# A transformer block on 8 cores: small turns move from the score-maximum bank to the score banks, products are reordered in even halves, and two units share one accumulator of values

## The chip, the cores and the metric

The kernel runs on all 8 cores of one Trainium2 chip. Each core computes its own share of the batch and nothing is exchanged. The metric is device microseconds of the slowest core. Each core has TensorE (PE), VectorE (DVE), ScalarE (ACT), GpSimd (POOL) and SyncE (SP), which here only issues DMAs.

## What is computed

```python
xn = layernorm(x)                        # x: 32 x 256 x 128, so 4 sequences of 256 tokens a core
q, k = rope(xn @ Wq.T + bq), rope(xn @ Wk.T + bk);  v = xn @ Wv.T + bv     # 16 heads of 8
attn = softmax(q @ k.T / sqrt(8));       a = (attn @ v) @ Wo.T + bo
scores = sigmoid(xn @ Wr.T)              # 32 experts, grouped top-4 routing, weights w scaled by 2.5
expert_e = (silu(xn @ gate_e.T) * (xn @ up_e.T)) @ down_e.T                # 64 wide, plus one shared of 128
out = x + a + sum_e(w_e * expert_e) + shared
```

## The kernel before

All matrices that matter are held in two fp32r pieces, so a product of 512 columns is three matmuls (L427, L428, L429).

The work is an order written out by hand, one loop over steps s = -2 to 39 on every engine. Attention goes by *halves*: a unit u is one sequence and four of its heads, and each of its two halves is two heads. There are 16 units and 32 halves. In step s TensorE runs `attention(s)`: for half s it multiplies queries by keys into banks 2 and 3, from which VectorE takes the maximum over keys (`maxima`, L951). For half s-3 it computes the scores again, transposed, with the maxima subtracted, into banks 4 and 5, the *score banks*, from which ScalarE takes the exponential (`exponentials`, L686, into the tile PT). In an odd half the unit is complete: `turn_max` (L539) transposes the maxima, and VectorE subtracts them from the queries (`shift_queries`, L956).

Experts go two by two, as *m* = 0 to 33 (17 for each 512 tokens: the shared one and 16 pairs). From step 3 on, step s has m = s-1: `gate(m)` and `up(m)` on TensorE, and `down(m-3)`. Between them stand ScalarE's tanh (L700), VectorE's `gated` (L986, which frees the bank of the gate) and `times_up` (L992, which frees the bank of up), the multiplication by the router's weights (`weighted`, L797 on GpSimd, L1001 on VectorE for the last one), and the split into two pieces (ScalarE L708, then `rest_h`: GpSimd L801, VectorE L1007 for the last two). `down` waits for `rest_h` of its m.

`values(u)` (L532) multiplies the exponentials by the values, in every even step from 4, `VLAG` steps behind. Two units make an output of 512 columns: ScalarE copies it out (`keep_out`, L693), TensorE transposes it in four pieces (`turn_out`, L546), VectorE divides by the sums (`divide`, L962 and L965). After every two such outputs it is turned back (L551), projected by Wo (L556) and added to x (L981). The experts' sum is turned (L562) and added as well. These are the *small turns*: "w" (router weights), "out", "back", "wo", "y".

Every small turn, and the turn of the maxima, is written to bank 2, where also the products for the maxima go. So `turn` waits for `maxima(s)` of its own step, and `attention` waits until all turns of earlier steps have been read:

```python
wait(pe, mx_used, min(s + 1, HALVES))      # turn: the maxima of this step have been taken
...
wait(pe, mx_used, s)                       # attention
wait(pe, misc_used, max([misc[use] + 1 for use in misc if step_of[use] < s], default=0))
```

The second routing pass (`route(1, part)`, ten parts on VectorE) stands in steps 3 to 12. SyncE issues its DMAs in order: spills and reloads of the queries and keys, the third chunk of expert weights in step 8, which waits until GpSimd has split expert 10 (L776, in that step), and `spread`, which fetches router weights for two pairs into the tile WB for `weighted`.

## Time and profile before

| | |
|---|---|
| median of 3 runs | 219.85 us (219.32 to 220.07) |
| profiled execution, its own time | 218.58 us |
| its span, slowest core (core 6) | 217.0 us |
| spans of the 8 cores | 212.2 to 217.0 us |
| busy, core 6 | PE 164.6, DVE 141.1, POOL 119.2, ACT 97.7 us |
| first product for the maxima starts | 50.82 us into the span |

The span runs from the first to the last instruction. Its own time is 1.58 us more, which lies around the span. Times below are microseconds from the start of the span of core 6. Matmuls overlap, so a matmul's duration is longer than the distance to the next one; distances between starts are what counts.

### The profile page before, as it was taken

Reading aid. Unit: us, or ns where it says so; the run is one execution under the profiler, and the core shown is the slowest. Engines: PE = TensorE matmul, PEld = TensorE weight load, DVE = VectorE, ACT = ScalarE, POOL = GpSimd, SP = SyncE. Lnnn points to the kernel's source line nnn. Section 1 sums busy time; section 2 is a strip of 40 time slices with the busy share of each in tenths; the row PEclk is TensorE's granted clock in tenths of the full one; section 3 lists DMA queues with packets and bytes.
Section 4 is the critical chain, followed back from the end, with each engine's and each line's share of the span. In section 5 each row is a group of like instructions: output and inputs, shape, how many; then the busy total and the mean of one; then the engine's idle time right before and its main releaser. Section 6 shows DMA issues by size and latency. Waiting matters only on the chain.

```text
span 217.0 us, 3952 instructions; the slowest of 8 cores (212.2 to 217.0 us)
## 1 busy us (share of the span) xinstructions
PE 164.6 (76%) x1066; PEld 109.0 (50%) x1066; DVE 141.1 (65%) x310; ACT 97.7 (45%) x154; POOL 119.2 (55%) x96
## 2 busy tenths in 40 slices
PE   0079794536568977969499979989969999999853
PEld 0067583435445445545255545555546565566532
DVE  3464999712368598797977376776666876754622
ACT  0155650220044466535246754664735375475610
POOL 8725292820414687564497864644854458467400
PEclk9999969885975899988969999999999999999975
DMA  4962022423920325289670404302140440440001
GB/s 102 243 186 110 5 75 102 150 86 109 210 56 34 109 95 168 80 247 194 153 197 18 97 15 97 96 5 59 38 124 2 104 114 5 100 94 3 2 3 48
DMA packets 13829, 20.25 MB, mean 93 GB/s; under 512 B 1456, under 2 KB 6704, under 8 KB 13808
## 3 DMA queue, kind: packets, MB, share of 16 engines
q1 hardware_dynamic: 12992, 19.37, 33.5%
q10 hardware_dynamic: 816, 0.63, 1.3%
q8 instruction: 10, 0.16, 0.3%
q14 instruction: 11, 0.09, 0.2%
HBM read 16.19 MB, written 3.80 MB: 92 GB/s over the span
## 4 chain that ended last, share of the span: by engine, by line
PE 39%; DMA 17%; DVE 16%; issue 11%; SPq 9%; POOL 3%; ACT 2%; DVEq 0%; ACTq 0%; POOLq 0%
PE psum L427 8%; DVE MX L951 7%; DMA woT<-wo_w 7%; PE psum L532 6%; DMA spill<-qk 6%; PE psum L429 6%; PE psum L428 6%; DVE chain L986 4%; PE psum L510 4%; SPq L343 3%; PE psum L539 3%; DMA WB<-wide 3%; PE psum L423 2%; PE psum L546 2%; DVE chain L992 1%
## 5 line engine op out<-in xcount | busy, mean ns | idle before, releaser
L797 POOL TENSOR_TENSOR chain<-chain,WB 128x512 f32<-128x512 f32 x31 | 39.8, 1283 | 53.6 <-DVE chain L992 35.2
L686 ACT ACTIVATE PT<-psum 128x1024 f32<-128x1024 f32 x32 | 32.8, 1024 | 50.0 <-PE psum L517 50.0
L951 DVE TENSOR_REDUCE MX<-psum 128x4 f32<-128x1024 f32 x32 | 39.1, 1223 | 22.8 <-PE psum L510 22.8
L427 PE MATMUL psum<-xs,wm 128*128 128x512 f32 x68 | 34.0, 500 | 9.4 <-DVE chain L986 6.8
L801 POOL TENSOR_TENSOR h<-chain,h 128x512 fp32r<-128x512 f32 x32 | 41.1, 1285 | 0.0
L708 ACT ACTIVATE h<-chain 128x512 fp32r<-128x512 f32 x34 | 21.4, 629 | 16.0 <-POOL chain L797 14.2
L992 DVE SCALAR_TENSOR_TENSOR chain<-chain,psum 128x512 f32<-128x512 f32 x34 | 23.4, 687 | 7.9 <-PE psum L429 5.1
L428 PE MATMUL psum<-xs,wm 128*128 128x512 f32 x68 | 28.5, 418 | 0.0
L429 PE MATMUL psum<-xs,wm 128*128 128x512 f32 x68 | 28.4, 418 | 0.0
L986 DVE SCALAR_TENSOR_TENSOR chain<-chain,psum 128x512 f32<-128x512 f32 x34 | 23.1, 681 | 6.3 <-ACT chain L700 5.4
L510 PE MATMUL psum<-KS,QS 24*128 24x256 f32 x128 | 17.1, 344 | 11.3 <-DMA QS<-spill 5.3
L423 PE MATMUL psum<-tab 128*128 128x128 f32 x88 | 15.7, 352 | 11.4 <-DMA tab<-table 11.4
L510 PEld LDWEIGHTS psum<-KS,QS 24*128 24x128 f32 x128 | 10.7, 198 | 24.1 <-issue 24.0
L423 PEld LDWEIGHTS psum<-tab 128*128 128x128 f32 x88 | 15.4, 267 | 12.1 <-issue 11.6
L700 ACT ACTIVATE chain<-psum 128x512 f32<-128x512 f32 x34 | 20.2, 594 | 2.6 <-PE psum L429 2.5
L427 PEld LDWEIGHTS psum<-xs,wm 128*128 128x128 f32 x68 | 13.4, 197 | 15.7 <-issue 11.9
L532 PE MATMUL psum<-PT,V 128*32 128x256 f32 x256 | 18.9, 417 | 0.0
L776 POOL TENSOR_TENSOR wm<-stage,wm 128x384 fp32r<-128x384 f32 x12 | 12.1, 1008 | 11.8 <-ACT wm L640 11.4
L427 PE MATMUL psum<-h,wm 128*128 128x512 f32 x34 | 14.6, 429 | 4.8 <-POOL h L801 2.7
L956 DVE TENSOR_TENSOR QS<-QS,psum 128x256 fp32r<-128x256 f32 x16 | 6.7, 421 | 15.9 <-PE psum L539 15.9
L517 PE MATMUL psum<-QS,KS 25*128 25x256 f32 x128 | 16.6, 337 | 0.0
L429 PEld LDWEIGHTS psum<-xs,wm 128*128 128x128 f32 x68 | 13.8, 202 | 3.3
(112 smaller groups left out, 253.9 us busy)
## 6 DMA issues: line engine op xcount, KB each, us to landing
WB<-wide SPq DMA_DIRECT2D x32, 256.0 KB, 4.4
spill<-qk SPq DMA_DIRECT2D x12, 256.0 KB
stage<-moe_w SPq DMA_DIRECT2D x2, 1152.0 KB, 12.4
KS<-spill SPq DMA_DIRECT2D x16, 96.0 KB
QS<-spill SPq DMA_DIRECT2D x16, 96.0 KB
WB<-moe_w SPq DMA_DIRECT2D x1, 960.0 KB, 12.8
y<-x_all SPq DMA_DIRECT2D x4, 128.0 KB, 1.9
tab<-table ACTq DMA_DIRECT2D x1, 352.0 KB, 9.7
```

The costliest lines, as they stand in the source:

```text
L423: pe.matmul(YB[:, 0:P], ident, ident, start=True, stop=True)
L427: pe.matmul(out, w1, x1, start=start, stop=False)
L428: pe.matmul(out, w2, x1, start=False, stop=False)
L429: return pe.matmul(out, w1, x2, start=False, stop=stop)
L510: last = pe.matmul(MXB[e][:, block * L:(block + 1) * L], QS[r:r + ROWS, u, block * P:(block + 1) * P], KS[r:r + ROWS, b, g, :], start=True ...
L532: last = pe.matmul(PVB[32 * j:32 * j + 32, (g % 2) * L:(g % 2 + 1) * L], V[:, b * QB + kb, GH * g + j, :], PT[:, j, kb * L:(kb + 1) * L], ...
L686: act.activation(PT[:, 2 * pair:2 * pair + 2, :], psum[:, 4:6, :], ACT.Exp, scale=1.0 / float(np.sqrt(np.float32(HD)))).then_inc(p_done, 1)
L797: pool.tensor_tensor(chain[:, m % CHAIN, :], chain[:, m % CHAIN, :], WB[:, w % WIDE_SLOTS, r % 2, :], ALU.mult).then_inc(c_done, 1)
L801: pool.tensor_tensor(h2[:, m % 2, :], chain[:, m % CHAIN, :], raw(h1[:, m % 2, :]), ALU.subtract).then_inc(h2_done, 1)
L951: v.tensor_reduce(columns[:, 2 * pair:2 * pair + 2, :, ROWS], psum[:, 2:4, :].rearrange("p e (q c) -> p e q c", q=QB), AX.X, ALU.max).then ...
L986: v.scalar_tensor_tensor(ch, ch, 1.0, GB[:, :], ALU.add, ALU.mult).then_inc(a_done, 1)
L992: v.scalar_tensor_tensor(ch, ch, 0.5, UB[:, :], ALU.mult, ALU.mult).then_inc(b_done, 1)
```

## The change

1. **Places.** The turn of the maxima stays in bank 2, in half of it, with semaphores of its own (`max_turned`, `shifted`). The small turns go into the score banks, in odd steps only; they wait for the exponential of their step (`p_done`) in place of the maxima. `attention` waits for their readers as before, and for `shifted`.
2. **Order on TensorE.** Odd step: attention, gate, down, turn of the maxima, small turns, up. Even step: gate, attention, down, up, values. Before, every step had attention, gate, down, first turn, up, further turns, values.
3. **Order on VectorE.** `gated` stands ahead of `shift_queries`. `times_up` of an odd step moves to the head of the next even step; that of an even step stands behind the turns. Routing stands behind them too.
4. **Order on ScalarE.** In even steps tanh stands ahead of the exponential.
5. **Values.** The zero-padded values have two layouts, so that the two units of an output accumulate in the same 256 columns, with columns 0 to 7 and 8 sums from the one, 16 to 24 from the other. The output is 256 columns, copied and turned at half the size (2 transposes for 4). PT holds two units. Values trail by 6 steps for 4. ScalarE writes the values in 6 copies for 3.
6. **Steps.** Routing of the second 512 tokens in steps 1 to 10 for 3 to 12, its weights turned in 11 for 15. The first "y" is cut in two, in steps 23 and 25. "wo" 2 is in step 35 for 34. "out" 7 stays in 36, in which now stands the last `values` too.

```diff
-VLAG = 4
+VLAG = 6
-ROUTE_STEP = 3
+ROUTE_STEP = 1
-Y_AT = 23, 38
+Y_AT = 23, 25, 38
-    W_STEPS = (-1, 15)
-    BACK_AT = 14, 22, 30, 37
-    WO_AT = 18, 26, 34, 38
+    W_STEPS = (-1, 11)
+    OUT_AT = 9, 13, 17, 21, 25, 29, 33, 36
+    BACK_AT = 15, 23, 31, 37
+    WO_AT = 19, 27, 35, 38
...
+        MAXIMA = MXB[0][:, 0:L]
+        PLACE = {"w": SB[1][0:E, :], "out": SB[0][:, 0:L], "back": SB[0][:, L:T], "wo": SB[1][:, 0:L], "y": SB[1][:, L:T]}
...
-                wait(pe, mx_used, min(s + 1, HALVES))
+                wait(pe, p_done, min(s - LAG + 1, HALVES))
                 wait(pe, misc_used, misc[use])
-                emit(use[1]).then_inc(misc_done, 1)
+                emit(use[1], PLACE[use[0]]).then_inc(misc_done, 1)
...
                     wait(pe, mx_used, s)
-                    wait(pe, misc_used, max([misc[use] + 1 for use in misc if step_of[use] < s], default=0))
+                    wait(pe, shifted, s // 2)
                 if 0 <= n < HALVES:
-                    pe.wait_ge(misc_used, misc["max", nu] + 1)
+                    pe.wait_ge(shifted, nu + 1)
                     wait(pe, p_done, n)
+                    wait(pe, misc_used, max([misc[use] + 1 for use in misc if step_of[use] < s], default=0))
...
                     for j in range(GH):
-                        last = pe.matmul(PVB[32 * j:32 * j + 32, (g % 2) * L:(g % 2 + 1) * L], V[:, b * QB + kb, GH * g + j, :],
-                                         PT[:, j, kb * L:(kb + 1) * L], start=(kb == 0), stop=(kb == 1))
+                        last = pe.matmul(PVB[QUAD * j:QUAD * j + QUAD, :], V[:, g % 2, b * QB + kb, GH * (g // 2) + j, :],
+                                         PT[:, GH * (u % 2) + j, kb * L:(kb + 1) * L], start=(u % 2 == 0 and kb == 0), stop=(u % 2 == 1 and kb == 1))
...
-                wait(act, pv_done, n // 2)
+                wait(act, pv_done, n // 2 - 1)
```

The loop of VectorE after the change (left out: `divide`, and the additions of "wo" and "y"):

```python
            for s in STEPS:
                m = expert(s)
                if s % 2 == 0 and 0 <= expert(s - 1) < MU:
                    times_up(expert(s - 1))
                if 0 <= s < HALVES:
                    maxima(s)
                if 0 < m < MU:
                    gated(m)
                if queries_at(s) is not None:
                    shift_queries(queries_at(s))
                for kind, n in turns_at(s):
                    ...
                if s % 2 == 0 and 0 <= m < MU:
                    times_up(m)
                if ROUTE_STEP <= s < ROUTE_STEP + ROUTE_PARTS:
                    route(1, s - ROUTE_STEP)
                if m - 1 == MU - 1:
                    weighted(m - 1)
                if MU - LAST_H <= m - 2 < MU:
                    rest_h(m - 2)
```

On TensorE, from the end of `down` in odd step 17 to the down of step 18, before (L539 is the turn of the maxima, L510 and L517 are attention):

```order
L539 MATMUL psum<-tab,MX 128x128 x2
L427 MATMUL psum<-xs,wm 128x512
L428 MATMUL psum<-xs,wm 128x512
L429 MATMUL psum<-xs,wm 128x512
L510 MATMUL psum<-KS,QS 128x256 x2
L517 MATMUL psum<-QS,KS 128x256 x2
L510 MATMUL psum<-KS,QS 128x256 x2
L517 MATMUL psum<-QS,KS 128x256 x2
L427 MATMUL psum<-xs,wm 128x512
L428 MATMUL psum<-xs,wm 128x512
L429 MATMUL psum<-xs,wm 128x512
L427 MATMUL psum<-h,wm 128x512
```

The same place in the changed kernel, whose lines lie some five further down (L544 maxima, L550 a turn of values, L515 and L522 attention):

```order
L544 MATMUL psum<-tab,MX 128x128 x2
L550 MATMUL psum<-tab,OT 128x128 x2
L432 MATMUL psum<-xs,wm 128x512
L433 MATMUL psum<-xs,wm 128x512
L434 MATMUL psum<-xs,wm 128x512
L432 MATMUL psum<-xs,wm 128x512
L433 MATMUL psum<-xs,wm 128x512
L434 MATMUL psum<-xs,wm 128x512
L515 MATMUL psum<-KS,QS 128x256 x2
L522 MATMUL psum<-QS,KS 128x256 x2
L515 MATMUL psum<-KS,QS 128x256 x2
L522 MATMUL psum<-QS,KS 128x256 x2
```

A gate now stands between up and the even half's attention, and the turn of values, at half its size, stands right behind the turn of the maxima.

On VectorE, the end of the program before, from `times_up` of m = 33 on (step 34, then 35 and 36), with the semaphores that each waits for:

```order
L992 SCALAR_TENSOR_TENSOR chain<-chain,psum 128x512 [waits u_done,a_done]
L1001 TENSOR_TENSOR chain<-chain,WB 128x512 [waits c_done,b_done,wide_in1]
L1007 TENSOR_TENSOR h<-chain,h 128x512 [waits h2_done,h1_done]
L962 RECIPROCAL rs<-psum 128x16 [waits misc_done]
L965 TENSOR_TENSOR ON<-psum,rs 128x2x64 [waits rs_done]
L1007 TENSOR_TENSOR h<-chain,h 128x512 [waits h2_done,h1_done]
```

And in the changed kernel:

```order
L1005 SCALAR_TENSOR_TENSOR chain<-chain,psum 128x512 [waits u_done,a_done]
L994 TENSOR_TENSOR x_all<-psum,x_all 128x256 [waits misc_done]
L1014 TENSOR_TENSOR chain<-chain,WB 128x512 [waits c_done,b_done,wide_in1]
L1020 TENSOR_TENSOR h<-chain,h 128x512 [waits h2_done,h1_done]
L976 RECIPROCAL rs<-psum 128x16 [waits misc_done]
L978 TENSOR_TENSOR ON<-psum,rs 128x2x64 [waits rs_done]
L1020 TENSOR_TENSOR h<-chain,h 128x512 [waits h2_done,h1_done]
```

The addition of "wo" 2 (L994), which before stood ahead of `times_up` of m = 33, now stands between it and `weighted` of m = 33 (L1014).

On TensorE, the last steps before, from `values(15)` at the end of step 34:

```order
L532 MATMUL psum<-PT,V 32x256 x8
L427 MATMUL psum<-h,wm 128x512
L428 MATMUL psum<-h,wm 128x512
L429 MATMUL psum<-h,wm 128x512
L427 MATMUL psum<-h,wm 128x512
L428 MATMUL psum<-h,wm 128x512
L429 MATMUL psum<-h,wm 128x512
L546 MATMUL psum<-tab,OT 128x128 x4
L427 MATMUL psum<-h,wm 128x512
```

And in the changed kernel, from `values(14)` at the end of step 34:

```order
L537 MATMUL psum<-PT,V 32x256 x8
L432 MATMUL psum<-h,wm 128x512
L433 MATMUL psum<-h,wm 128x512
L434 MATMUL psum<-h,wm 128x512
L560 MATMUL psum<-woT,OTn 128x128 x2
L432 MATMUL psum<-h,wm 128x512
L433 MATMUL psum<-h,wm 128x512
L434 MATMUL psum<-h,wm 128x512
L537 MATMUL psum<-PT,V 32x256 x8
L550 MATMUL psum<-tab,OT 128x128 x2
L432 MATMUL psum<-h,wm 128x512
```

The projection "wo" 2 (L560) now follows `down(31)`, and `values(15)` (the second L537) stands between `down(32)` and the turn of values that needs its result.

## Rows read from the trace of the kernel before

**Rows 1.** One core by stretch: busy us and count per engine, granted clock, DMA share, GB/s

```profile
50.80:112.70 61.90, 48.85 (x303) 30.65 (x303) 45.95 (x109) 26.33 (x41) 33.89 (x29) 0.83 0.52 136
112.70:130.90 18.20, 15.89 (x118) 9.75 (x114) 11.44 (x16) 11.12 (x18) 13.32 (x12) 0.98 0.26 61
130.90:189.80 58.90, 53.33 (x396) 32.91 (x392) 41.31 (x58) 32.57 (x48) 34.13 (x27) 1.00 0.28 68
189.80:217.00 27.20, 20.63 (x125) 13.76 (x121) 11.34 (x20) 11.40 (x17) 10.14 (x8) 0.85 0.12 30
```

**Rows 2.** Timeline of halves 17 and 18: start us, us, engine, line, operation

```profile
130.92 0.39 PE L510 MATMUL psum<-KS,QS 24*128 24x256 f32 x2
...
131.53 1.23 DVE L951 TENSOR_REDUCE MX<-psum 128x4 f32<-128x1024 f32 x1 [0.68 <-PE psum L510]
...
132.16 0.40 PE L427 MATMUL psum<-h,wm 128*128 128x512 f32 x1
...
132.39 0.40 PE L428 MATMUL psum<-h,wm 128*128 128x512 f32 x1
...
132.54 0.59 ACT L700 ACTIVATE chain<-psum 128x512 f32<-128x512 f32 x1
...
133.12 0.41 PE L539 MATMUL psum<-tab,MX 128*128 128x128 f32 x2
...
133.35 0.47 PE L427 MATMUL psum<-xs,wm 128*128 128x512 f32 x1
...
133.63 0.42 DVE L956 TENSOR_TENSOR QS<-QS,psum 128x256 fp32r<-128x256 f32 x1 [0.88 <-PE psum L539]
...
133.97 0.68 DVE L986 SCALAR_TENSOR_TENSOR chain<-chain,psum 128x512 f32<-128x512 f32 x1
...
134.41 0.38 PE L510 MATMUL psum<-KS,QS 24*128 24x256 f32 x2
...
136.83 0.68 PE L556 MATMUL psum<-woT,OTn 128*128 128x128 f32 x4 [0.31 <-DVE MX L951]
...
137.27 0.48 PE L427 MATMUL psum<-xs,wm 128*128 128x512 f32 x1
...
138.14 1.07 PE L532 MATMUL psum<-PT,V 128*32 128x256 f32 x16
...
139.14 0.39 PE L510 MATMUL psum<-KS,QS 24*128 24x256 f32 x2
```

**Rows 3.** Timeline, step 20: a turn of attention values and its division

```profile
145.16 0.63 PE L546 MATMUL psum<-tab,OT 128*128 128x128 f32 x4 [0.42 <-DVE MX L951]
...
146.25 0.29 DVE L965 TENSOR_TENSOR ON<-psum,rs 128x128 f32<-128x128 f32 x1
```

**Rows 4.** ScalarE's copies of the values, all of them: busy us, mean ns

```profile
L677 ACT ACTIVATE V<-psum 128x384 f32<-128x384 f32 (+1 forms) x3 | 1.4, 473 | 0.0
```

**Rows 5.** Timeline, both routing passes: the same two casts

```profile
36.23 0.23 DVE L934 CAST fourth<-i 128x2 f32<-128x2 uint32 x2
...
96.64 1.16 DVE L934 CAST fourth<-i 128x2 f32<-128x2 uint32 x2
```

**Rows 6.** Timeline, SyncE's chunk load and GpSimd's wait for router weights

```profile
90.03 0.58 SPq L321 DMA_DIRECT2D stage<-moe_w  x1
...
105.79 1.27 POOL L797 TENSOR_TENSOR chain<-chain,WB 128x512 f32<-128x512 f32 x1 [5.14 <-DMA WB<-wide]
```

**Rows 7.** Timeline, the last steps

```profile
204.34 0.47 PE L427 MATMUL psum<-h,wm 128*128 128x512 f32 x1
204.42 0.69 DVE L1001 TENSOR_TENSOR chain<-chain,WB 128x512 f32<-128x512 f32 x1 [0.17 <-DVE chain L992]
...
206.64 0.60 PE L546 MATMUL psum<-tab,OT 128*128 128x128 f32 x4
...
207.91 0.68 DVE L1007 TENSOR_TENSOR h<-chain,h 128x512 fp32r<-128x512 f32 x1
...
208.74 0.69 PE L427 MATMUL psum<-h,wm 128*128 128x512 f32 x1 [1.51 <-DVE h L1007]
```

182 lines of the change are left out of this document (95 added, 87 removed).

## The prediction, written before the changed kernel ran

> **What bounds the kernel now.** I first cut the span of the slowest core into stretches at the starts of halves, and read busy time and clock of each [rows 1]. From 130.9 to 189.8, halves 17 to 30, TensorE is busy for 53.3 of 58.9 us at full clock, the engine nearest to its limit, and yet 5.6 us are idle. VectorE has 41.3 us there and GpSimd 34.1. In halves 0 to 12, 61.9 us, no engine is above 80%, and the clock is 0.83. So the long middle is TensorE's order of work plus a few gaps, and the early part is waits and transfers.
>
> Second, the timeline of two halves shows where the gaps are [rows 2]. Half 17 starts at 130.92 and half 19 at 139.14, so a pair takes 8.22 us, and seven of them would take 57.5. The stretch has 58.9, as "y" in step 23 costs 1.4 more. Inside a pair, the product down starts at 132.16, its second matmul 0.23 behind, so it is done by 132.85. The turn of the maxima starts only at 133.12, 0.36 after VectorE's maximum ended (131.53 + 1.23 = 132.76). Wait 0.27. The even half's attention starts at 134.41, again 0.36 after the shifted queries were ready (133.63 + 0.42 = 134.05), while up, begun at 133.35, was through by about 134.12. Wait 0.29. The small turn of the even step starts at 136.83. Attention and gate and down take there what they took in the odd half to 132.85, that is 1.93 from 134.41, so TensorE was free from 136.34. Wait 0.49, for the maxima of a step whose bank the turn only borrows. Together 1.05 us of 8.22.
>
> Third, early and late. In step 8 SyncE is held until 90.03 for a chunk load, and behind it in its queue are eight loads of keys and the router weights that GpSimd gets at 105.79, after 5.14 us of idleness [rows 6]. At the end everything hangs on `rest_h` of the last m, at 207.91, then `down(33)` at 208.74 and 8.3 us of turns, additions and store [rows 7].
>
> **The change, part by part.** All distances are from [rows 2] unless said.
>
> *The pair of steps, new.* Odd half: attention at 0, down begins at 1.24 and the turn of the maxima at 2.20, as before (133.12 - 130.92), because VectorE's maximum takes as long. That turn takes 0.23 (133.12 to 133.35). The small turn now follows with no wait of its own: the exponential reads scores written with the same attention and takes less than the maximum's 1.23, an assumption that the tanh at 132.54, which in ScalarE's order stands behind it, supports. Turn "out" is 4 transposes before and 2 after. By the turn of the maxima, which has 2, it costs 0.22. Up takes 0.78, a product with a change of operand type ahead of it. Sum 3.43. Even half: the gate follows up directly, so 3 x 0.23 = 0.70. Attention and down 1.93, with the change in front of down: in the odd half attention, gate and down took 1.93 of which the second product is 0.70, so attention plus one product is 1.24. Up 0.70. Values 1.00 (138.14 to 139.14), and 0.18 for two changes of type. Sum 3.82. The pair: 7.25 us. "wo" turns are matmuls at 0.44 (136.83 to 137.27), 0.2 more.
>
> *Does anything else hold that pair?* `gated` starts 0.1 after tanh, which ends at 133.13, 2.21 into the pair, takes 0.68, and so ends at 3.0. It frees the gate's bank for 3.43: 0.1 in hand after a wake of 0.36. The shift is behind it, to about 3.35, and is wanted only by attention behind the gate at 4.13: no stall. The division of "out" takes 1.38 from turn to end (145.16 to 146.54 [rows 3]), and ends near 3.9. With the wake it is 4.27: a stall of 0.1 that I take as nothing. VectorE has 5.9 us per pair now (41.3 / 7), GpSimd 4.9, both below 7.25. If that cover goes, VectorE is the next bound.
>
> *Halves 17 to 30.* 7 x 7.25 = 50.8, plus 0.4 for two "wo". In steps 23 and 25 two small turns stand together, and the second waits until the first has been read, with up queued behind it on TensorE. By the division of [rows 3], 1.38 + 0.36 less the turn's own 0.23 is 1.5 each, 3.0. Sum 54.2 against 58.9: **-4.7**.
>
> *Halves 13 to 16.* 18.2 us for two pairs. Router weights and maxima are turned one after the other there, through the same bank, which moves to step 11. GpSimd also splits weights there (13.3 us busy of 18.2), and I take 7.5 for a pair: 15.0, **-3.2**.
>
> *Halves 0 to 12.* Two routing parts leave steps 3 and 4 for steps 1 and 2, in which VectorE had no experts, and the first `values` leaves step 4. Against that, routing now stands behind `times_up` in an even step and delays the next maximum. From 45.9 us busy of 61.9 [rows 1] I take VectorE as the bound in steps 5 to 8. What is gained by step 8 comes through to the chunk load at 90.03 and so to 105.79, since loads and landing stay 15.8 us. The casts of routing show the price of company: 0.23 us in the first pass and 1.16 in the second [rows 5]. Bounds: 0, if the routing's new place eats all, and -5, the idle at 105.79. I take **-3.0**, nearer the second, as 1.9 us of values at half clock leaves too.
>
> The Trainium skill ("SBUF — State Buffer", "SBUF: two separate sides") says that VectorE with two SBUF inputs or in a two-port mode and GpSimd exclude each other for a whole instruction. By this rule eight of ten parts keep their price of about 0.9 us in company, and two lose it; [rows 5] agree with it in size. It speaks against the change where more routing meets `weighted`.
>
> *Ahead of half 0.* Six copies of values for three. One takes 0.47 [rows 4]. Two pairs of them stand ahead of the second rounding of keys and queries, which leads to the spill and the first attention. I take 0.15 for each extra copy ahead, **+0.3**. Bounds: 0 and 2 x 0.47 = 0.9. The second memset of ones on VectorE lies in a wait for a transfer.
>
> *The end.* Here the change lengthens the path. `weighted` of m = 33 ran at 204.42 [rows 7], before anything of step 35. Now the addition of "wo" 2 stands ahead of it on VectorE, and it waits for a turn behind `down(31)` on TensorE. Down starts at 204.34 and takes 0.8, the turn at 205.15, its reader 0.8 later (0.4 of turn, 0.36 of wake), the addition 0.4: `weighted` at 206.4, **+2.0**. `rest_h(32)`, `down(32)` and all behind it are as late. Then `values(15)` stands between `down(32)` and the turn that before followed it at once at 206.64: 1.0, plus a copy by ScalarE, 0.4 (half of tanh's 0.59 plus start) and two wakes of 0.25: **+1.9**. `divide` stands ahead of `rest_h(33)`, so that one starts at 211.8 for 207.91. The rest is unchanged: **+4.0** with rounding. Bounds: +2.0, if only one of them counts, and +5.0, if the emptier TensorE is granted less clock (0.85 now [rows 1]).
>
> **Sum.** +0.3 - 3.0 - 3.2 - 4.7 + 4.0 = -6.6 us. The profiled execution has a span of 217.0 and its own time of 218.58, so 212.0. The median of the runs is 1.27 above that execution: **213.2 us**.
>
> **The rivals.** Write p for a pair, A for halves 0 to 12. The whole change is 9p - 68.9 + A: nine pairs, less 77.1 for what they take now, plus 0.5 and 3.4 for company, splits and double turns, plus 4.3 for start and end.
>
> 1. *Early stage gains nothing.* Routing behind `times_up` makes each maximum late by what it gained. A = 0, p = 7.25: -3.6, **216.3**. For it: the casts at 1.16. Against it: two parts go where VectorE is idle.
> 2. *The end costs less and the early part gains all of its wait.* A = -5, end +2: -10.6, **209.2**. For it: every wait of `weighted` is a chain that starts earlier. Against it: the order of VectorE at the end is fixed by the program.
> 3. *Slower: VectorE becomes the bound of the pair.* Now gated, shift, division and `times_up` are one chain behind tanh, and the odd step's `times_up` waits in the next step. If tanh starts behind a late exponential or a copy, gate, attention and up of the even step are each late. With p = 8.2, no shorter than now, and A = -1: +3.9, **223.7**. It decides from p = 8.0 on (A = -3) or 7.66 (A = 0). Against it: VectorE's 5.9 us.
> 4. *No difference.* p = 7.75 and A = -1 cancel the end: **219.8**. The change takes a wait off the pair and another appears at half its size.
>
> **Chances.** Forecast (211 to 215.5) 0.48, rival 1 0.17, rival 2 0.17, rival 3 0.12, rival 4 0.06. About 0.3% is what a measurement here can tell from no change. Faster by more 0.82, within 0.06, slower 0.12. The range of 8 in 10 leaves out rival 3 and the lower half of rival 2: 209.0 to 219.5.
>
> **What would show each step.** Two halves apart in the middle: 7.2 to 7.4 us, not 8.2, with no wait of a small turn on the maxima; a wait of some 1.5 us before the second turn in steps 23 and 25. VectorE's idle time falls in the middle. The chunk load leaves at about 87 instead of 90. At the end `rest_h(33)` starts 4 us later, counted from half 31, behind `divide`. The forecast is wrong if the pair keeps near 8, if the first attention moves by more than 1 us, or if routing lengthens the steps 5 to 10.

## The result: 4.5% faster, with the end longer by 3.2 us

The changed kernel takes 211.76 us (209.19 to 216.59, four runs) beside 219.96 us (219.32 to 220.43) for the kernel before on the same chip. The ratio is 0.9545, 95% interval 0.9475 to 0.9615; it leaves out two of the four runs (212.89 and 216.59 us), since in them one half of the chip was slower at a lower clock, which also holds for the profile of "all of them" below (its other four cores have 55.6, 14.6, 50.8 and 25.7 us in the stretches of the second table). The own time of the profiled execution is 209.19 us, 9.4 less than the 218.58 of before, where the sum had said 212.0. The forecast of 213.2 was 1.4 too high against the median of all four runs, and 3.3 against the 209.9 of the two that the ratio keeps.

First the stretches of the slowest core, core 4, cut at the same products as in [rows 1]: attention of half 0, of half 13, of half 17, of half 31, and the end of the span. Columns as there.

```profile
50.30:110.30 60.00, 47.36 (x286) 29.93 (x286) 44.29 (x107) 25.43 (x41) 33.45 (x29) 0.82 0.53 140
110.30:124.60 14.30, 14.30 (x112) 8.98 (x108) 11.05 (x16) 10.37 (x17) 13.07 (x12) 1.00 0.27 76
124.60:178.00 53.40, 50.92 (x391) 32.84 (x388) 41.14 (x62) 32.48 (x49) 34.71 (x28) 1.00 0.29 75
178.00:207.60 29.60, 21.07 (x139) 13.41 (x135) 11.49 (x21) 11.40 (x18) 10.25 (x9) 0.90 0.10 28
```

Halves 17 to 30 went from 58.9 to 53.4 us with nearly the same work on every engine: TensorE's idle time there is 2.5 us of what were 5.6, and its busy time, a union of overlapping matmuls, is 2.4 less. Halves 13 to 16 went from 18.2 to 14.3. The end grew from 27.2 to 29.6.

One core is a narrow base, so from here on the stretches are medians over the 8 cores of one profiled execution, cut at the starts of the maxima (L951 before, L965 after):

| us | to half 0 | halves 0-12 | 13-16 | 17-30 | end | pair 17, 18 |
|---|---|---|---|---|---|---|
| before | 50.42 | 61.86 | 17.95 | 58.91 | 25.54 | 8.22 |
| after | 50.48 | 58.62 | 14.60 | 53.34 | 28.78 | 7.15 |
| difference | +0.1 | -3.2 | -3.4 | -5.6 | +3.2 | -1.07 |
| predicted | +0.3 | -3.0 | -3.2 | -4.7 | +4.0 | -0.97 |

**The pair.** The timeline of halves 17 and 18 in core 4, to be laid beside [rows 2]:

```profile
124.60 0.38 PE L515 MATMUL psum<-KS,QS 24*128 24x256 f32 x2
...
125.22 1.23 DVE L965 TENSOR_REDUCE MX<-psum 128x4 f32<-128x1024 f32 x1 [0.43 <-PE psum L515]
...
126.59 0.41 PE L544 MATMUL psum<-tab,MX 128*128 128x128 f32 x2
...
126.93 0.41 PE L550 MATMUL psum<-tab,OT 128*128 128x128 f32 x2
...
127.16 0.47 PE L432 MATMUL psum<-xs,wm 128*128 128x512 f32 x1
...
127.93 0.39 PE L432 MATMUL psum<-xs,wm 128*128 128x512 f32 x1
...
128.72 0.38 PE L515 MATMUL psum<-KS,QS 24*128 24x256 f32 x2
```

The small turn (L550) follows the turn of the maxima (L544) at once. The gate of the even half (L432 at 127.93) follows up without a gap, and attention (L515) follows the gate. From 124.60 to 127.93 are 3.33 us for the odd half; the next pair starts at 131.75, so the even half has 3.82, exactly the sum's. Inside it the gate takes 0.79 and not 0.70. The odd half is 0.10 shorter than the sum's 3.43: the turn of the maxima starts 1.99 after attention and not 2.20, and takes 0.34 and not 0.23.

What TensorE still waits for in the whole middle, by the view of waits (engine, line, releaser, us in total, times, longest):

```profile
PE psum L567 <- DVE ON L978: 1.7, 1, 1.7
PE psum L567 <- ACT OTn L678: 0.8, 1, 0.8
```

These are the second turns of steps 25 and 23, the two pieces of "y". The waits on MX have gone. Steps 23 and 24 take 8.2 us and 25 and 26 take 9.2, together 3.1 above two plain pairs; the prediction had 3.0, as 1.5 for each, and they are 1.05 and 2.05.

**The end.** The same core, beside [rows 7]; L560 is "wo" 2, L994 its addition, L1014 `weighted` of m = 33, L1020 `rest_h`:

```profile
192.90 0.61 PE L560 MATMUL psum<-woT,OTn 128*128 128x128 f32 x4
193.62 0.42 DVE L994 TENSOR_TENSOR x_all<-psum,x_all 128x256 f32<-128x256 f32 x1 [1.58 <-PE psum L560]
193.96 0.68 DVE L1014 TENSOR_TENSOR chain<-chain,WB 128x512 f32<-128x512 f32 x1
194.56 0.69 DVE L1020 TENSOR_TENSOR h<-chain,h 128x512 fp32r<-128x512 f32 x1
...
195.39 0.48 PE L432 MATMUL psum<-h,wm 128*128 128x512 f32 x1 [1.88 <-DVE h L1020]
...
196.26 1.07 PE L537 MATMUL psum<-PT,V 128*32 128x256 f32 x16
197.51 0.38 ACT L705 ACTIVATE OT<-psum 128x256 f32<-128x256 f32 x1 [2.10 <-PE psum L537]
198.04 0.41 PE L550 MATMUL psum<-tab,OT 128*128 128x128 f32 x2 [0.71 <-ACT OT L705]
198.56 0.26 DVE L976 RECIPROCAL rs<-psum 128x16 f32<-128x16 f32 x1 [3.31 <-PE psum L550]
198.92 0.29 DVE L978 TENSOR_TENSOR ON<-psum,rs 128x128 f32<-128x128 f32 x1
199.13 0.68 DVE L1020 TENSOR_TENSOR h<-chain,h 128x512 fp32r<-128x512 f32 x1
199.95 0.47 PE L432 MATMUL psum<-h,wm 128*128 128x512 f32 x1 [1.50 <-DVE h L1020]
```

VectorE is idle for 1.58 us for the addition of "wo" 2, with `weighted` queued behind it, and for 3.31 us for the last output, with the last `rest_h` queued behind that. TensorE then waits 1.88, 0.71 and 1.50 us. Counted from the attention of half 31, `weighted(33)` is 1.3 later than before and `rest_h(33)` 3.0 (medians 15.91 for 14.57 and 21.08 for 18.07).

### The profile page after: what moved, and what is told of

It is laid out like the page before. It is cut to its first block, busy times and chain, and to the rows that moved or that the text cites. A ratio compares the mean times of both kernels' runs of the same rounds, so it can differ in the third digit from the quotient of the medians.

```text
span 207.6 us, 3925 instructions; the slowest of 8 cores (204.3 to 207.6 us)
## 1 busy us (share of the span) xinstructions
PE 160.7 (77%) x1050; PEld 108.4 (52%) x1050; DVE 143.0 (69%) x312; ACT 96.2 (46%) x157; POOL 119.2 (57%) x96
## 4 chain that ended last, share of the span: by engine, by line
PE 52%; DMA 12%; DVE 9%; issue 8%; POOL 7%; SPq 7%; ACT 3%; DVEq 0%; POOLq 0%; ACTq 0%
PE psum L432 12%; PE psum L433 9%; PE psum L434 9%; DMA spill<-qk 6%; PE psum L537 6%; PE psum L515 5%; SPq L348 3%; POOL chain L811 3%; DMA WB<-wide 3%; PE psum L428 3%; POOL h L815 2%; PE psum L544 2%; DMA x_all<-x 2%; SPq L332 2%; DMA QS<-spill 1%
## 5 line engine op out<-in xcount | busy, mean ns | idle before, releaser
L965 DVE TENSOR_REDUCE MX<-psum 128x4 f32<-128x1024 f32 x32 | 39.1, 1223 | 18.6 <-PE psum L515 18.5
L815 POOL TENSOR_TENSOR h<-chain,h 128x512 fp32r<-128x512 f32 x32 | 41.1, 1286 | 0.0
L432 PE MATMUL psum<-xs,wm 128*128 128x512 f32 x68 | 32.0, 470 | 6.5 <-DVE chain L999 4.7
L712 ACT ACTIVATE chain<-psum 128x512 f32<-128x512 f32 x34 | 20.2, 594 | 18.2 <-PE psum L434 18.2
L433 PE MATMUL psum<-xs,wm 128*128 128x512 f32 x68 | 27.9, 410 | 0.0
L434 PE MATMUL psum<-xs,wm 128*128 128x512 f32 x68 | 27.8, 409 | 0.0
L515 PE MATMUL psum<-KS,QS 24*128 24x256 f32 x128 | 17.2, 348 | 8.2 <-DMA QS<-spill 5.8
L428 PE MATMUL psum<-tab 128*128 128x128 f32 x88 | 16.5, 364 | 8.9 <-DMA tab<-table 8.9
L432 PE MATMUL psum<-h,wm 128*128 128x512 f32 x34 | 15.6, 458 | 8.4 <-POOL h L815 5.1
L515 PEld LDWEIGHTS psum<-KS,QS 24*128 24x128 f32 x128 | 10.4, 198 | 20.3 <-issue 20.3
L428 PEld LDWEIGHTS psum<-tab 128*128 128x128 f32 x88 | 15.9, 274 | 9.5 <-issue 9.1
L432 PEld LDWEIGHTS psum<-xs,wm 128*128 128x128 f32 x68 | 13.2, 195 | 14.1 <-issue 10.3
L537 PE MATMUL psum<-PT,V 128*32 128x256 f32 x256 | 18.1, 402 | 0.0
L522 PE MATMUL psum<-QS,KS 25*128 25x256 f32 x128 | 16.3, 333 | 0.0
L434 PEld LDWEIGHTS psum<-xs,wm 128*128 128x128 f32 x68 | 13.4, 198 | 3.3
L433 PEld LDWEIGHTS psum<-xs,wm 128*128 128x128 f32 x68 | 13.6, 200 | 1.0
## 6 DMA issues: line engine op xcount, KB each, us to landing
stage<-moe_w SPq DMA_DIRECT2D x2, 1152.0 KB, 12.2
```

The costliest lines, as they stand in the source:

```text
L428: pe.matmul(YB[:, 0:P], ident, ident, start=True, stop=True)
L432: pe.matmul(out, w1, x1, start=start, stop=False)
L433: pe.matmul(out, w2, x1, start=False, stop=False)
L434: return pe.matmul(out, w1, x2, start=False, stop=stop)
L515: last = pe.matmul(MXB[e][:, block * L:(block + 1) * L], QS[r:r + ROWS, u, block * P:(block + 1) * P], KS[r:r + ROWS, b, g, :], start=True ...
L537: last = pe.matmul(PVB[QUAD * j:QUAD * j + QUAD, :], V[:, g % 2, b * QB + kb, GH * (g // 2) + j, :], PT[:, GH * (u % 2) + j, kb * L:(kb + ...
```

## The experiments

Each kernel is the changed one with one edit, unless it says more. Of those with one profiled run and no timed rounds only stretches are read. The code up to half 13 is the same in the changed kernel and in the kernels that only edit the end, and their medians for halves 0 to 12 are 57.3 to 58.6, so a difference under about 1.3 us says nothing there. The medians over the cores, of all of them:

| us | halves 0-12 | 13-16 | 17-30 | end | pair 17, 18 |
|---|---|---|---|---|---|
| before | 61.86 | 17.95 | 58.91 | 25.54 | 8.22 |
| after | 58.62 | 14.60 | 53.34 | 28.78 | 7.15 |
| turns behind the maxima in bank 3 | 58.48 | 14.77 | 53.93 | 28.87 | 7.38 |
| turns in even steps | 57.45 | 16.78 | 57.52 | 32.50 | 8.14 |
| attention first in all steps | 59.07 | 15.61 | 55.99 | 29.29 | 7.78 |
| values trail by 4 steps | 60.10 | 14.66 | 53.45 | 26.91 | 7.27 |
| routing in steps 3 to 12 | 61.34 | 15.87 | 53.39 | 30.84 | 7.16 |
| loads behind the spread | 57.27 | 14.63 | 53.37 | 30.02 | 7.16 |
| second turn behind up | 57.38 | 14.62 | 52.07 | 30.53 | 7.15 |
| last chain early in step 35 | 57.30 | 14.62 | 53.34 | 27.84 | 7.15 |
| last chain early in 35 and 36 | 57.35 | 14.62 | 53.38 | 24.97 | 7.15 |
| all of them | 57.73 | 14.62 | 50.82 | 25.47 | 7.15 |
| all but the loads, last values earlier | 57.38 | 14.63 | 50.82 | 24.66 | 7.15 |

### What makes the pair shorter: the bank, the step, or the order

**Back in the maxima's bank, in odd steps.** The small turns go to bank 3 and wait for the maxima of their step, as before, but in odd steps, right behind the turn of the maxima.

```diff
-        PLACE = {"w": SB[1][0:E, :], "out": SB[0][:, 0:L], "back": SB[0][:, L:T], "wo": SB[1][:, 0:L], "y": SB[1][:, L:T]}
+        PLACE = {"w": MXB[1][0:E, :], "out": MXB[1][:, 0:L], "back": MXB[1][:, L:T], "wo": MXB[1][:, 0:L], "y": MXB[1][:, L:T]}
...
-                wait(pe, p_done, min(s - LAG + 1, HALVES))
+                wait(pe, mx_used, min(s + 1, HALVES))
...
                     wait(pe, shifted, s // 2)
+                    wait(pe, misc_used, max([misc[use] + 1 for use in misc if step_of[use] < s], default=0))
...
-                    wait(pe, misc_used, max([misc[use] + 1 for use in misc if step_of[use] < s], default=0))
```

> The changed kernel, but all small turns go to bank 3, one of the two banks of the products for the maxima, and wait for the maxima of their step as before the change; attention waits for their readers before the products for the maxima. Theory A: what pays is that a small turn stands in an odd step right behind the turn of the maxima, which waits for the same maxima anyway, so the bank is free by then: a pair of halves stays at 7.15 us, the whole within 0.5 us of the changed kernel. Theory B: the score banks pay, since the wait for the maxima is gone: a pair goes to 7.6 or more and the whole 4 us up.

Measured: 210.83 us, ratio to before 0.9595 (0.9520 to 0.9670). The pair is 7.38, between the two theories and nearer A, and the middle is 0.6 longer than after. The place of the turns in other banks is worth 0.23 us in this pair, about as much in the two others that have a plain "out", and nothing in those that have a "wo" (7.26 for 7.27); 0.84 of the 1.07 stay without it. The wait on the maxima costs nothing behind the turn of the maxima, which has waited for them already.

**In the even steps, in the score banks.** "out", "back" and "wo" one step later, between down and up of the even step, where they wait for the exponential alone. The last ones of them and "y" stay where they are.

```diff
-    OUT_AT = 9, 13, 17, 21, 25, 29, 33, 36
-    BACK_AT = 15, 23, 31, 37
-    WO_AT = 19, 27, 35, 38
+    OUT_AT = 10, 14, 18, 22, 26, 30, 34, 36
+    BACK_AT = 16, 24, 32, 37
+    WO_AT = 20, 28, 35, 38
...
-                if not odd and 0 <= m < MU:
+                early = not odd and 0 <= m < MU
+                if early:
+                    for use in turns_at(s):
+                        turn(use, TURNS[use[0]], s)
                     up(m)
...
-                for use in turns_at(s):
+                for use in () if early else turns_at(s):
```

> The changed kernel, but "out", "back" and "wo" stand one step later, in even steps between down and up, still in the score banks (the last ones, and "y", stay where they are). Theory A: the odd step is what makes them free, since they stand there behind the turn of the maxima. In an even step a turn waits for the exponential of its step, which ends 5.85 us into the pair, while down is done at 5.4: with the wake a wait of 0.6, and the division then ends near 7.3, so the next attention waits too. A pair goes from 7.15 to between 7.7 and 8.0, halves 17 to 30 to about 56 (less up to 2 for the double steps with "y", which are gone). Theory B: once a turn needs no bank of the maxima, its step doesn't matter: the pair stays at 7.15 and the middle falls to 51.

Measured, one profiled run: 219.01 us, pair 8.14, middle 57.5: nearly all of the pair's gain is gone, more than either side of the expectation had, and of the middle's 5.6 us 1.4 are left, though no step of the middle has two turns any more. The timeline of its core 4 shows where (lines three further down, L701 the exponential):

```profile
129.50 0.39 PE L515 MATMUL psum<-KS,QS 24*128 24x256 f32 x2
...
130.22 1.02 ACT L701 ACTIVATE PT<-psum 128x1024 f32<-128x1024 f32 x1
...
131.59 0.41 PE L550 MATMUL psum<-tab,OT 128*128 128x128 f32 x2 [0.69 <-ACT PT L701]
```

With the gate ahead of attention, only the three matmuls of down lie between attention and the turn, and the exponential runs to 131.24. By the view TensorE is idle for 0.69 us, and up and values stand behind it. By the starts of its products, down is through at 130.74 and the turn starts at 131.59, so 0.85 of the 0.99 us that this pair loses are here. An exponential is as good a reason to wait as a maximum; what removes the wait is a place where one of the two has been waited for already.

**Attention first in every step.** The other half of the reorder undone: attention ahead of the gate and the exponential ahead of tanh in even steps too.

```diff
-                if odd:
-                    attention(s)
+                attention(s)
...
-                if not odd:
-                    attention(s)
...
-                if s % 2 == 0 and 0 <= m < MU:
-                    tanh(m)
...
-                if s % 2 and 0 <= m < MU:
+                if 0 <= m < MU:
                     tanh(m)
```

> The changed kernel, but attention stands ahead of the gate in even steps too (and the exponential ahead of tanh on ScalarE, as before the change). Theory A: the gate in front covers the shift of the queries and the division. Shifted queries are ready 3.34 us into the pair and up is done at about 3.3, so with the wake of 0.36 attention waits 0.4 in every even step, and 0.9 where a division (ready at 3.9) comes before: a pair goes from 7.15 to 7.5 and 8.0, the middle (halves 17 to 30) 53.4 to 57.5, the whole 5 to 8 us up. Theory B: the gate's lead only moves the wait, and the middle stays within 0.5 us.

Measured: 216.39 us, pair 7.78, middle +2.65, halves 13 to 16 +1.0. The direction is that of theory A, the size of the middle two thirds of what it had: pairs with an "out" are at 7.78 and the others at 7.56, where it had 8.0 and 7.5. In core 4 (VectorE's lines five further up: L965 is the shift, L973 the division):

```profile
129.91 0.41 DVE L965 TENSOR_TENSOR QS<-QS,psum 128x256 fp32r<-128x256 f32 x1
130.59 0.29 DVE L973 TENSOR_TENSOR ON<-psum,rs 128x128 f32<-128x128 f32 x1
...
131.03 0.38 PE L515 MATMUL psum<-KS,QS 24*128 24x256 f32 x2 [0.56 <-DVE ON L973]
```

Attention waits 0.56 us, and not for the shifted queries, ready at 130.32, but for the reader of the small turn (L973, to 130.88). So the gate's 0.70 us ahead of attention cover the division, which lies between the turn and the next write of the score banks. The score banks pay in full only with the reordered gate. Of the two, order and step carry more: with them and bank 3 the pair is 7.38, with the score banks and the old order 7.78. Bank 3 with the old order was not run, and the outputs of half the size were never undone. A part of the 1.07 is only that this pair has another turn than before, an "out" of 0.23 us for a "wo" of 0.44: with the values trailing by 4 steps it has a "wo" again and takes 7.27.

**Values trail by 4 steps.** The two-step trail undone, with "out", "back" and "wo" two steps earlier and all of the layout kept.

```diff
-VLAG = 6
+VLAG = 4
-    OUT_AT = 9, 13, 17, 21, 25, 29, 33, 36
-    BACK_AT = 15, 23, 31, 37
-    WO_AT = 19, 27, 35, 38
+    OUT_AT = 7, 11, 15, 19, 23, 27, 31, 35
+    BACK_AT = 13, 21, 29, 37
+    WO_AT = 17, 25, 33, 38
```

> The changed kernel with the values trailing by 4 steps again, as before the change: values(u) in step 2u+4, "out" in steps 7 to 35, "back" in 13 to 37, "wo" in 17 to 38. Theory A: the trail pays nothing in the middle, because the exponential of the step ends 5.85 us into a pair and values begin at 6.1: the pair stays at 7.15, halves 17 to 30 within 0.5 of 53.3. The first values return to step 4, where the clock is at its lower level: halves 0 to 4 take 21 us for 19.2. At the end values(15) no longer stands in the chain: 26 to 27 us for 28.8. Theory B: the trail and the doubled tile of exponentials pay in every pair, which goes to 7.5 or more.

Measured: 208.06 us, ratio 0.9387 (0.9315 to 0.9459), which lies narrowly below the interval of the changed kernel. The middle is the same within 0.1, halves 0 to 12 take 60.1 for 57.3 to 58.6, and the end is 1.9 shorter. The longer trail buys something early and costs more late.

### Where the early gain comes from

**Routing in steps 3 to 12 again**, its weights turned in step 15, all else as changed.

```diff
-ROUTE_STEP = 1
+ROUTE_STEP = 3
-    W_STEPS = (-1, 11)
+    W_STEPS = (-1, 15)
```

> The changed kernel, but with the second routing pass in steps 3 to 12 and its weights turned in step 15, as before the change. Theory A: the early stage (halves 0 to 12, 61.9 us before, 58.6 after in the median of the cores) is shorter because two routing parts, 2.7 us of VectorE, moved into steps without experts: the stage goes back up by 2.5 to 3 us, and halves 13 to 16 by up to 1. Theory B: it is shorter because the first values left step 4 and since small turns no longer wait for maxima: it stays within 1 us of the changed kernel.

Measured: 215.49 us, ratio 0.9789 (0.9694 to 0.9884), 5.6 more than the 209.9 us of the changed kernel's two kept runs. Of that some 2 are in the end, whose code is the same (last section). Halves 0 to 12 are back at 61.3, and 13 to 16 are at 15.9. So without the two steps of routing all but 0.5 us of the early gain is gone, and over a third of what halves 13 to 16 gained. The parts of the early gain don't add: the shorter trail, above, with routing in its new steps, took 1.5 to 2.8 us of it as well. The loss is late in the stage: halves 9 to 12 take 27.5 us for 22.5 in the changed kernel, while halves 5 to 8 are 3.1 shorter (14.5 for 17.5). In the changed kernel `weighted` of m = 9 starts 51.9 after half 0 and half 13 another 6.5 later. With routing in its old steps it is 52.6 and 8.65, and in the kernel before 52.65 and 8.4. VectorE of core 6, step 12 of this experiment:

```profile
110.66 0.91 DVE L957 TENSOR_SCALAR wsum<-wsum 128x2 f32<-128x2 f32 x2
...
111.88 2.04 DVE L959 SCALAR_TENSOR_TENSOR wgt<-wgt,wsum 128x64 f32<-128x64 f32 x2
113.83 1.21 DVE L965 TENSOR_REDUCE MX<-psum 128x4 f32<-128x1024 f32 x1
```

From 110.66 to 113.83 the last part of routing stands ahead of the next maximum, which then starts without a pause. That is behind the last wait for router weights (105.28 in this core), where nothing makes up for it. In the changed kernel the same part starts at 98.03 in core 6, ahead of that wait, which lasts to 103.58.

**Loads of keys and queries behind the spread.** My forecast had the early gain pass through SyncE's queue. If that queue is the bound, the router weights should be fetched ahead of the eight key loads.

```diff
+                m -= 1
+                if 0 <= m < MU and m % KINDS and pair_of(m) % 2 and spreads < NT * PAIRS // 2:
+                    spread(spreads)
+                    spreads += 1
                 if s == 8:
                     load_k(2)
                     load_k(3)
...
-                m -= 1
-                if 0 <= m < MU and m % KINDS and pair_of(m) % 2 and spreads < NT * PAIRS // 2:
-                    spread(spreads)
-                    spreads += 1
```

> The changed kernel, but in SyncE's queue the loads of keys in step 8 and of queries in step 10 stand behind the router weights of their step instead of ahead of them. Theory: weighted of m = 9, which waits for router weights until 51.9 us after half 0 (52.7 before the change) is held by the eight loads ahead of them in the queue, 7 us of issue. Then it starts 3 to 5 us earlier, half 13 too, and the whole is 3 to 4 us below the changed kernel. Rival: what is ahead of it is the transfer of the chunk of weights, which stays ahead, and the stage gains under 1 us.

Measured: 210.67 us, ratio 0.9628 (0.9559 to 0.9698): no gain to be told. `weighted(9)` did start 3.7 us earlier (48.2 after half 0 for 51.9), and half 13 then came 9.9 later instead of 6.5 (7.3 to 11.4 over the cores). Core 4 shows what took the time, one engine after the other (lines one higher up):

```profile
97.02 2.50 DVE L958 SCALAR_TENSOR_TENSOR wgt<-wgt,wsum 128x64 f32<-128x64 f32 x2
99.45 1.21 DVE L964 TENSOR_REDUCE MX<-psum 128x4 f32<-128x1024 f32 x1
```

```profile
100.81 0.41 PE L543 MATMUL psum<-tab,MX 128*128 128x128 f32 x2 [1.60 <-DVE MX L964]
101.25 0.60 PE L488 MATMUL psum<-tab,wgt 128*32 128x128 f32 x4
```

```profile
101.94 0.59 ACT L677 ACTIVATE wT<-psum 32x512 f32<-32x512 f32 x1 [2.61 <-PE psum L488]
...
102.96 0.51 ACT L648 ACTIVATE wm<-stage 128x384 fp32r<-128x384 f32 x1
```

```profile
96.92 1.28 POOL L810 TENSOR_TENSOR chain<-chain,WB 128x512 f32<-128x512 f32 x1 [0.30 <-DMA WB<-wide]
...
103.61 1.02 POOL L789 TENSOR_TENSOR wm<-stage,wm 128x384 fp32r<-128x384 f32 x1 [4.17 <-ACT wm L648]
```

GpSimd no longer waits for router weights (0.30 us), but 4.17 for ScalarE's part of a weight split. ScalarE has that queued behind the copy of the turned router weights, which waits 2.61 for TensorE, which waits 1.60 for a maximum, which stands behind the last part of routing. The early stage has a second chain of nearly the same length. The transfer is one of two, and taking one away was worth nothing here.

That the two operations at 97.02 take 2.50 us, beside GpSimd's `weighted` and `rest_h` (from 96.92 to 99.43), when the same two take 0.36 at 99.08 in the changed kernel's core 6, in GpSimd's pause between 98.69 and 103.58, is the price of company of [rows 5] once more, here sevenfold. The Trainium skill ("SBUF — State Buffer", "SBUF: two separate sides") has a VectorE instruction with two SBUF inputs, as these are, and a GpSimd instruction that reads SBUF exclude each other for the whole instruction. By an estimate, two instructions that each wait out one of GpSimd's 1.28 us come to 2.6, and the trace agrees with 2.50.

### The end and the double steps

**`weighted` and `rest_h` ahead of the turns' additions**, in steps 35 and 36, on VectorE alone.

```diff
+            def last_chain(m):
+                if m - 1 == MU - 1:
+                    weighted(m - 1)
+                if MU - LAST_H <= m - 2 < MU:
+                    rest_h(m - 2)
...
+                if s in (35, 36):
+                    last_chain(m)
...
-                if m - 1 == MU - 1:
-                    weighted(m - 1)
-                if MU - LAST_H <= m - 2 < MU:
-                    rest_h(m - 2)
+                if not (s in (35, 36)):
+                    last_chain(m)
```

> The changed kernel, but on VectorE in steps 35 and 36 the experts' last chain (weighted of m = 33, then rest_h of 32 and 33) stands ahead of the addition of "wo" 2 and of the division of "out" 7. Theory: the end of the changed kernel is longer because VectorE's last chain waits for turns (rest_h(33) starts 21.1 us after half 31 for 18.1 before). Then down(33) is no longer late, only values(15), its copy, the turn, the division and the turn back are in line: back(3) at 20.1 after half 31 for 22.7, so 2.6 us less than the changed kernel, the other stages as they are. Rival: the end is held by the attention's own branch (values(15) in step 36), and the order on VectorE is worth under 0.5 us.

Measured: 204.94 us, ratio 0.9302 (0.9211 to 0.9394). The end is 24.97, 3.8 shorter, and 0.6 shorter than in the kernel before, though the last `values` stands in it. VectorE of core 6:

```profile
189.12 0.69 DVE L1014 TENSOR_TENSOR chain<-chain,WB 128x512 f32<-128x512 f32 x1 [0.17 <-DVE chain L1005]
...
189.73 0.68 DVE L1020 TENSOR_TENSOR h<-chain,h 128x512 fp32r<-128x512 f32 x1
...
190.53 0.42 DVE L994 TENSOR_TENSOR x_all<-psum,x_all 128x256 f32<-128x256 f32 x1
...
190.87 0.68 DVE L1020 TENSOR_TENSOR h<-chain,h 128x512 fp32r<-128x512 f32 x1
```

`weighted` runs 0.17 after the last `times_up`, and both `rest_h` are over before the last output is divided.

**The same in step 35 alone** (`if s == 35`), to part the two terms of the prediction's end.

> The changed kernel with one of the two orders at the end undone: in step 35 weighted of m = 33 and rest_h of m = 32 stand ahead of the addition of "wo" 2; in step 36 the division stays ahead of rest_h of m = 33. Theory: the two terms of the end are separate. Then weighted(33) starts about 14.6 us after half 31 instead of 16.0, and rest_h(33) 19.7 instead of 21.1: the end falls from 28.8 by 1.4, and the other 2.4 of the 3.8 that both together gave belong to the division, and to the clock that is granted at the end. Rival: the first order alone gives most of it.

Measured, one profiled run: `weighted(33)` and `rest_h(33)` both 1.76 earlier, where the expectation had 1.4, and the end 27.84, 0.94 shorter. With both orders `rest_h(33)` is 5.16 earlier. So the last `rest_h` has two delays that add, as the sum had it: the addition ahead of `weighted`, and the division ahead of `rest_h` itself. The length of the end follows them less closely, since the clock has a share in it (last section).

**The second turn of a double step behind up**, so that up covers the reader of the first.

```diff
-                for use in turns_at(s):
+                for use in turns_at(s)[:1]:
                     turn(use, TURNS[use[0]], s)
                 if odd and 0 <= m < MU:
                     up(m)
+                for use in turns_at(s)[1:]:
+                    turn(use, TURNS[use[0]], s)
```

> The changed kernel, but where two small turns stand in one odd step (23 and 25) the second stands behind up instead of ahead of it. Theory: the cost of the double steps (1.05 and 2.05 us over a pair of 7.15) is TensorE's queue behind the second turn, which waits for the reader of the first. Then up fills that wait: step 23 costs 0.5, step 25 1.4, and halves 17 to 30 take 52.2 for 53.3. Rival: the additions and the division on VectorE are what is long, and the middle stays at 53.3.

Measured, one profiled run: middle 52.07, 1.27 shorter. The wait of step 23 is gone; that of step 25 is still there, since the division needs longer than up (core 4, lines two further down on VectorE):

```profile
156.61 0.29 DVE L980 TENSOR_TENSOR ON<-psum,rs 128x128 f32<-128x128 f32 x1
157.16 0.41 PE L567 MATMUL psum<-tab,yt 128*128 128x128 f32 x2 [0.96 <-DVE ON L980]
```

Step 25 has "out" and "y" together; in step 31 the other turn is "back", whose reader is one copy. That gives the next kernel.

**All of it.** The last chain early in 35 and 36, the second turn behind up, the loads behind the spread, and the second "y" in step 31.

```diff
-Y_AT = 23, 25, 38
+Y_AT = 23, 31, 38
```

> The changed kernel with VectorE's last chain ahead of the turns in steps 35 and 36, the loads of keys and queries behind the router weights, the second small turn behind up, and the second "y" in step 31 instead of 25. Theory: these are parts of different stages and add up: the end 25.0 instead of 28.8, the middle 51.5 instead of 53.3, halves 0 to 12 54.5 to 57, so 200 to 203 us. Rival: the loads and the second "y" give nothing, and the time stays at that of the order at the end alone, 204.9.

Measured: 202.04 us (201.25 to 203.89), ratio 0.9241 (0.9183 to 0.9299). Middle 50.82, end 25.47. Step 31 lies behind the middle, so a part of what the second "y" costs has moved to the end: `weighted(33)` stands 14.67 us behind half 31 here, for 14.17 with the last chain early alone. The 1.25 us that the middle gains over the kernel before this one are thus some 0.75 in all.

**Without the loads' new place, and the last `values` in step 35.**

```diff
-                if kb == 0 and 0 <= u < AU:
+                if kb == 0 and 0 <= u < AU - 1:
                     values(u)
+                if s == 35:
+                    values(AU - 1)
```

> The changed kernel with VectorE's last chain ahead of the turns in steps 35 and 36, the second small turn behind up, the second "y" in step 31, and values(15) in step 35, ahead of "wo" 2. SyncE's queue is as in the changed kernel. Theory: without values(15) the end is the chain of rest_h(33) and down(33), and takes 24 us for 25.0; the middle 50.8; halves 0 to 12 as in the changed kernel, since the load order gave nothing: 200.5 to 202 us. Rival: the load order did give something in the kernel that had it, and this one is 202.5 or more.

Measured: 202.18 us (201.39 to 205.11), ratio 0.9205 (0.9144 to 0.9265). The end is 24.66, 0.8 better than in the run above, and the whole is the same within the runs' spread. Nothing shows that the loads' place gives anything. Both kernels are some 17.6 us below the kernel before, and beat the changed one too.

## Why the prediction was near, and where it was wrong

**The pair: right in mechanism.** 7.15 for 7.25, with no wait of a small turn on the maxima, and the waits of the double steps at 3.1 for 3.0. The runs with the turns elsewhere and with attention first show that step and order pay most of it, the bank 0.23. What the halved outputs pay was not taken apart. The term was 0.10 too long around the turn of the maxima, and over seven pairs this is 0.7 of the 0.9 by which the middle beat its term (-5.6 for -4.7). VectorE as the next bound (rival 3) did not appear: it is busy for 41.1 us of 53.4.

**Halves 13 to 16: right in size.** -3.4 for -3.2. I had taken 7.5 for each of the two pairs, for company with GpSimd. They are 7.43 and 7.15, and the second is no longer than a pair of the middle. GpSimd is near its limit: its three operations of a step, split, `weighted` and `rest_h`, come every 3.6 us with hardly a gap. In core 6:

```profile
103.58 1.26 POOL L811 TENSOR_TENSOR chain<-chain,WB 128x512 f32<-128x512 f32 x1 [4.90 <-DMA WB<-wide]
104.80 1.27 POOL L815 TENSOR_TENSOR h<-chain,h 128x512 fp32r<-128x512 f32 x1
106.17 1.02 POOL L790 TENSOR_TENSOR wm<-stage,wm 128x384 fp32r<-128x384 f32 x1
107.15 1.29 POOL L811 TENSOR_TENSOR chain<-chain,WB 128x512 f32<-128x512 f32 x1
```

That does not make it the bound: in core 4 the profile has TensorE busy for all 14.30 us of the stretch (second row of the first block above), and GpSimd for 13.07. That router weights and maxima no longer meet there is worth some 1.3 us, by the run with routing in its old steps.

**Halves 0 to 12: the size right, the step wrong.** "What is gained by step 8 comes through to the chunk load at 90.03 and so to 105.79, since loads and landing stay 15.8 us." The chunk load did leave earlier, in core 6 at 84.77 (over the cores 83.7 to 88.5, for 86.7 to 90.7):

```profile
84.77 0.58 SPq L326 DMA_DIRECT2D stage<-moe_w  x1
85.51 7.07 SPq L348 DMA_DIRECT2D KS<-spill  x8
```

But in core 6 from there to `weighted(9)` at 103.58 are 18.8 us, not 15.8: the transfers took back more than half of the lead. By the medians, counted from half 0, the chunk load leaves 2.7 earlier (35.8 for 38.5), while the router weights of m = 7 are used no earlier at all (41.3 for 41.2), and those of m = 9 only 0.75 (51.9 for 52.65). Nor is it routing that lets the chunk load leave: with routing in its old steps it leaves as early, 35.3 after half 0. In core 6 of that run, with half 0 at 50.9:

```profile
86.45 0.58 SPq L326 DMA_DIRECT2D stage<-moe_w  x1
```

It leaves 36.9 after half 0 with the shorter trail and 37.6 with attention first, so some of the lead comes from these two parts. What the rest comes from was not tried. The other 2 us or so of the stage are gained behind the wait for the router weights of m = 9, where the last part of routing no longer holds VectorE (8.4 from `weighted(9)` to half 13 before, 6.5 after). Putting routing back gave both numbers of before (52.6 and 8.65). I had asked what comes through a wait for a transfer, and not what lies behind it. The choice of -3.0 between 0 and -5 was therefore right for a wrong reason.

**Ahead of half 0:** +0.1 for +0.3. The three more copies of values are covered.

**The end: two terms, both a little too large.** +3.2 for +4.0. `weighted(33)` came 1.35 later and not 2.0, of which 0.4 is that TensorE reaches down(31) 14.1 us after half 31 and not 14.5 (core 4, and core 6 of before). The second term, `values(15)` and its copy, is 1.65 for 1.9. The bound above, less clock for an emptier TensorE, was not reached here (only one core of the eight has 30.6 us), but other runs of the same end reach it, as the last section shows.

In all, the own time came out 2.8 below the sum, and all of the misses go the same way: the middle 0.9, the end 0.8, and 0.6 in the other three by the medians; the remaining 0.5 is the step from medians of the cores to the slowest core. The time alone would speak for rival 2, which had 209.2 us. Its mechanism did not come: it had -5 early and +2 at the end, and the stretches have -3.2 and +3.2. And that the median of all four runs, 211.76, lies so near the forecast is in part luck: the two runs that the ratio keeps have 209.9, below the forecast's 211 to 215.5.

## What to carry to other kernels

A borrowed buffer costs its wait only once: put a small product that must wait for a reader right behind another that has waited for it already, and look at the place before the bank. When something is gained ahead of a late transfer, look at what stands behind the transfer in the same engine's order, for that is where a move still counts. And at the end of a kernel, where nothing covers a wait any more, put the chain that the last products need ahead of the additions that nothing needs.

## What the runs showed of the hardware

**The clock at the end.** The tail's code is the same in the changed kernel and with routing in steps 3 to 12, and so are TensorE's waits in it (1.88, 0.71, 1.50 and 0.72 us). From half 31 to the end of the first of them both take 17.4 us. Behind it the one took 12.2 and the other 14.1. Stretches of core 4 of the changed kernel:

```profile
178.00:195.39 17.39, 15.51 (x106) 9.89 (x102) 9.23 (x16) 9.94 (x15) 10.25 (x9) 1.00 0.12 32
195.39:207.60 12.21, 5.56 (x34) 3.52 (x34) 2.26 (x5) 1.47 (x4) 0.00 (x0) 0.75 0.08 23
```

of core 1 with routing in steps 3 to 12:

```profile
183.80:201.18 17.38, 15.50 (x106) 9.83 (x102) 9.29 (x16) 9.94 (x15) 10.34 (x9) 1.00 0.12 32
201.18:215.30 14.12, 7.61 (x34) 4.29 (x34) 2.26 (x5) 1.47 (x4) 0.00 (x0) 0.53 0.07 20
```

and of core 0 with the last chain early in both steps, from the same down on:

```profile
194.00:204.00 10.00, 4.65 (x34) 2.71 (x34) 2.69 (x6) 1.61 (x4) 0.00 (x0) 0.98 0.10 28
```

The same 34 matmuls are granted 0.75, 0.53 and 0.98 of the full clock. After the wait of 1.88 us the clock fell to its lower level, half of the full one, 0.7 us later in the run with 0.53 (at 201.89) and 6.2 us later in the one with 0.75 (at 201.59); with waits of 0.71 at most it stayed up until 203.55. Why it fell sooner in one of two equal kernels is open. The two groups show over all cores: of the 32 cores of the four runs with this end (the changed kernel, routing in steps 3 to 12, loads behind the spread, second turn behind up), the 13 where the clock fell 22.4 us or more after the start of the maximum of half 31 have ends of 28.6 to 29.0 us, and the 19 where it fell 16.7 to 18.1 us after it have 30.0 to 31.1. So medians of 28.8 to 30.8 us belong to one and the same code. Of the 3.8 us that the last chain early in both steps gave, some 3.1 are the chain (the last "back" starts 19.0 us after that maximum, for 22.1 in the changed kernel; the expectation had it 2.6 earlier). The other 0.7 lie behind it: the clock fell some 0.9 us after the start of this "back" in the changed kernel, and 4.3 after it in the other.

**The wake of a wait.** Before, TensorE started the turn of the maxima 0.36 us after VectorE's maximum had ended (132.76 to 133.12 in [rows 2]); in the changed kernel it is 0.14 (126.45 to 126.59). With the turns in even steps it is 0.14 too (127.34 to 127.48 in core 4). The turn waits for one thing less in these kernels, the readers of its bank. That their number is the cause was not tried, and one run speaks against it: attention has five waits in the code of the run with attention first, and started 0.15 after the division (130.88 to 131.03), whose wait stands last. The small turn in the even step took 0.35 (131.24 to 131.59 in core 4), with two waits behind the one for the exponential. What stands behind the wait that ends last would fit all of these; that is argued, not shown.
